# A layer of attention and routed experts: rows transposed by TensorE, routed results accumulated in DRAM

### What does this kernel compute?

```python
xn = layernorm(x)                        # x: 4 x 2048 rows x 2048, float32
q, k, v = xn @ Wq + bq, xn @ Wk + bk, xn @ Wv + bv        # 16 heads of 128
a = softmax(causal(q @ k.T / sqrt(2048))) @ v @ Wp + bp
h = relu(xn @ shared_w1 + b1)            # 2 shared experts of width 1408
out = xn + h @ shared_w2 + b2
s = sigmoid(xn @ centroids.T) + bias     # 16 routed experts, the best 4 of each row
g = s at the best 4, divided by their sum
out += sum over e of g[e] * (relu(xn @ w1[e] + b1[e]) @ w2[e] + b2[e])
return x + a + out
```

### What was edited?

- The rows' high and low parts are transposed by TensorE through PSUM, and copied out by ScalarE and VectorE. The row tiles stand in the plan (`head_groups`), with query groups and the tables between them. All 16 query weights are loaded at the start into the place of the routed weights; the preload of expert 0 is gone, and the first unit gathers its weights after the query groups have used that place.
- GpSimd computes x + xn for each own row tile into `acc_rows`, two DRAM tensors of a column half each. A unit's second product does columns 0 to 1023 first, then 1024 to 2047 (its weights are laid out so), and each half is scattered to the rows in DRAM with an addition in the DMA.
- A head's product with the values comes one step later in the plan. The fillers before the first unit are `LEAD` = 72 us by the plan's costs, after the head's groups, and the fillers are spread over the first 40 units (`BESIDE`); the rest runs after them.
- The last stage has 14 places for weights in place of 9, loads them as the last unit releases their place, reads `acc_rows` a quarter of the columns at a time, and adds each product once. The 32 gathers and their additions are gone. `hs` is loaded in parts during the attention, `outT` in four parts.

```diff
+def head_groups():
+
+    out = [("row", t) for t in range(5)]
+    q = [("q", h, tt) for tt in range(2) for h in range(H)]
+    for t in range(5, 9):
+        out += [q.pop(0), q.pop(0), ("row", t)]
+    out += [q.pop(0), q.pop(0), ("tb1",)] + [q.pop(0) for _ in range(4)] + [("sc",)]
+    for t in range(9, LCH + 1):
+        out += [q.pop(0), ("row", t)]
+    out += q[:4] + [("tb2",)] + q[4:]
+    return out
 def filler_groups():
     out = []
-    for h in range(0, H, 2):
-        out += [("q", h, 0), ("q", h + 1, 0), ("q", h, 1), ("q", h + 1, 1)]
     for g in range(4):
-        out += [("v", g, j) for j in range(LCH)]
+        for j in range(LCH):
+            out += [("fu",)] if (g, j) == (0, 4) else []
+            out.append(("v", g, j))
         out += [("k", h, half, s) for h in range(4 * g, 4 * g + 4) for half in range(2) for s in range(2)]
     out += [("s", fc, tt) for fc in range(NSF) for tt in range(2)]
-    for n in range(H * OWN + 2):
+    for n in range(H * OWN + 3):
         h, i = divmod(n, OWN)
         if n < H * OWN:
             chunks = [("qk", h, i, c) for c in range(nchunks(i))]
             out += chunks[:1]
-            out += [("nm",) + divmod(n - 1, OWN)] if n > 0 else []
+        out += [("nm",) + divmod(n - 1, OWN)] if 1 <= n <= H * OWN else []
+        if n >= 3 and (n - 3) % 2:
+            h3, i3 = divmod(n - 3, OWN)
+            out += [("av", h3, i3 // 2)]
+        if n < H * OWN:
             out += chunks[1:]
-        elif n == H * OWN:
-            out += [("nm", H - 1, OWN - 1)]
-        if n >= 2:
-            h, i = divmod(n - 2, OWN)
-            out += [("tp", h, i, b) for b in range((2 * i + 2 + 7) // 8)]
-            out += [("av", h, i // 2)] if i % 2 else []
+        if 2 <= n < H * OWN + 2:
+            h2, i2 = divmod(n - 2, OWN)
+            out += [("tp", h2, i2, b) for b in range((2 * i2 + 2 + 7) // 8)]
     return out
...
+        for k in range(FCH):
+            out.append(("y", u, k))
+            if k == 2:
+                out.append(("h", u, 1))
+            if u + 1 < NU and k in (6, 9):
+                out.append(("x", u + 1, 0 if k == 6 else 1))
...
-LEAD = 115.0
-
-TBL_AT, TOK_AT = 14, 30
+
+LEAD, BESIDE = 72.0, 40
 
 
 def plan():
     f, r = filler_groups(), routed_groups()
-    out, done = [], 0.0
-    while f and done < LEAD:
+    out, done = head_groups(), 0.0
+    while done < LEAD:
         done += cost(f[0])
         out.append(f.pop(0))
-    ft, rt = sum(map(cost, f)), sum(map(cost, r))
+    ft, rt = sum(map(cost, f)), sum(cost(g) for g in r if g[1] < BESIDE)
...
-    d_yd = nc.dram_tensor("y_rows", [128 * NU, DM], F32).ap()
+    d_acc = [nc.dram_tensor("acc_rows%d" % i, [OWN * 128, DM // 2], F32).ap() for i in range(2)]
...
+        def rows_hi(t):
+
+            if t == 0:
+                pe.wait_ge(sem["cen_v"], 2)
+            pe.wait_ge(sem["x_hi"], t + 1)
+            for b in range(2):
+                bank(b)
+                for dc in range(8):
+                    m = pe.transpose(psb[b][:, dc * 128:(dc + 1) * 128],
+                                     xnb[t % 2][:, (8 * b + dc) * 128:(8 * b + dc + 1) * 128], identb[:])
+                m.then_inc(sem[FULL[b]], mark(FULL[b], ("hi", t, b)))
+
+        def rows_lo(t):
+            pe.wait_ge(sem["x_lo"], t + 1)
+            for b in range(2):
+                bank(2 + b)
+                for dc in range(8):
+                    m = pe.transpose(psb[2 + b][:, dc * 128:(dc + 1) * 128],
+                                     lob[:, (8 * b + dc) * 128:(8 * b + dc + 1) * 128], identb[:])
+                m.then_inc(sem[FULL[2 + b]], mark(FULL[2 + b], ("lo", t, b)))
+
+        def router(t):
+            bank(4)
+            for b in range(2):
+                evicted(pe, b, ("hi", t, b))
             for dc in range(NCH):
-                pe.matmul(ps[b][:, 0:32], xTo[:, dc, t * 128:(t + 1) * 128], chl[:, dc, :],
+                pe.matmul(ps[4][:, 0:32], xTo[:, dc, t * 128:(t + 1) * 128], chl[:, dc, :],
                           start=(dc == 0), stop=False)
-            pe.wait_ge(sem["loT_in"], 16 * (t + 1))
+            for b in range(2):
+                evicted(pe, 2 + b, ("lo", t, b))
             for dc in range(NCH):
-                m = pe.matmul(ps[b][:, 0:16], lofm[:, dc, :], chl[:, dc, 0:16], start=False, stop=(dc == NCH - 1))
-            m.then_inc(sem[FULL[b]], mark(FULL[b], ("rt", t)))
-
-        def tables():
-
-            pe.wait_ge(sem["table_v"], at("table_v", "mask"))
-            bank(4)
-            pe.matmul(ps[4][:, 0:128], trb[:, 0:128], mskT[:], start=True, stop=True)
-            pe.matmul(ps[4][:, 128:256], trb[:, 128:256], mskT[:], start=True, stop=True).then_inc(
-                sem[FULL[4]], mark(FULL[4], "count"))
-            pe.wait_ge(sem["table_v"], at("table_v", "g6"))
-            bank(4)
-            for t in range(OWN):
-                m = pe.transpose(psb[4][0:114, t * 128:(t + 1) * 128], g6s[:, t, :], identb[:])
-            m.then_inc(sem[FULL[4]], mark(FULL[4], "g6"))
-
-        for gi, g in enumerate(PLAN):
+                m = pe.matmul(ps[4][:, 0:16], lofm[:, dc, :], chl[:, dc, 0:16], start=False, stop=(dc == NCH - 1))
+            m.then_inc(sem[FULL[4]], mark(FULL[4], ("rt", t)))
...
+                _, u, kk = g
+                pe.wait_ge(sem["w_in%d" % (11 + kk)], 16 * (u + 1))
+                for it in (2 * kk, 2 * kk + 1):
+                    half, fc = divmod(it, FCH)
+                    if it == 0:
+                        evicted(pe, 4, ("h", u, 0))
+                    if it == 8:
+                        evicted(pe, 4, ("h", u, 1))
+                    for q in (2 * half, 2 * half + 1):
+                        if fc == 0:
+                            bank(q)
+                        o = 11 * 2048 + it * 1024 + (q % 2) * 512
+                        m = pe.matmul(ps[q][:], hT[:, fc, :], W[:, o:o + 512], start=(fc == 0), stop=(fc == FCH - 1))
+                        if fc == FCH - 1:
+                            m.then_inc(sem[FULL[q]], mark(FULL[q], ("y", u, half)))
...
+                s = t - 1
+                dst = xTo if s < OWN else xTs
+                filled(ac, 0, ("hi", s, 0))
+                ac.activation(dst[:, 0:8, (s % 8) * 128:(s % 8) * 128 + 128],
+                              psb[0].rearrange("p (a c) -> p a c", a=8), AF.Copy).then_inc(sem[FREE[0]], 1)
+                if s < OWN:
+                    filled(ac, 2, ("lo", s, 0))
+                    if s >= 1:
+                        filled(ac, 4, ("rt", s - 1))
+                    ac.activation(lofm[:, 0:8, :], psb[2].rearrange("p (a c) -> p a c", a=8),
+                                  AF.Copy).then_inc(sem[FREE[2]], 1)
...
+                _, u, kk = g
+                half = kk // 10
                 if u >= 1:
-                    ac.wait_ge(sem["y_out"], 16 * u)
-                for q in (0, 2):
-                    filled(ac, q, ("y", u))
-                    ac.activation(ybuf[:, q * 512:(q + 1) * 512], ps[q][:], AF.Copy,
-                                  scale=gsl[:, u:u + 1]).then_inc(sem[FREE[q]], 1)
-        for t in range(OWN):
-            ac.wait_ge(sem["xa_in"], 16)
-            ac.wait_ge(sem["rstd1"], 1)
-            ac.activation(acc[:, t, :], acc[:, t, :], AF.Identity, scale=stab[:, OWN + t, 0:1],
-                          bias=stab[:, t, 1:2]).then_inc(sem["acc_a"], 1)
+                    ac.wait_ge(sem["y_out%d" % half], 16 * u)
+                filled(ac, 2 * half, ("y", u, half))
+                ac.activation(ybuf[:, half * 1024:half * 1024 + 512], ps[2 * half][:], AF.Copy,
+                              scale=gsl[:, u:u + 1]).then_inc(sem[FREE[2 * half]], 1)
...
-            ve.tensor_tensor(acc[:, t, :], acc[:, t, :], gth[n % 3][:], ALU.add).then_inc(sem["gadd"], 1)
-
-        def final_add(d):
+                ve.tensor_copy(bh[:], d_[:]).then_inc(sem["vstep"], step())
+
+        for d in range(4):
+            ve.wait_ge(sem["ad_in%d" % (d % 2)], 16 * (d // 2 + 1))
             for t in range(OWN):
                 filled(ve, t, ("c", d))
-                if d == 0:
-                    ve.wait_ge(sem["acc_a"], 1 + t)
-                if (t < 4 or d > 0):
-                    ve.wait_ge(sem["gadd"], TOPK * t + TOPK)
-                ve.tensor_tensor(acc[:, t, d * 512:(d + 1) * 512], acc[:, t, d * 512:(d + 1) * 512], ps[t][:],
-                                 ALU.add).then_inc(sem[FREE[t]], 1)
-
-        for n in range(16):
-            gather_add(n)
-        final_add(0)
-        for t in range(4, OWN):
-            evicted(ve, t, ("c", 0))
-        for n in range(16, 32):
-            gather_add(n)
-        for d in range(1, 4):
-            final_add(d)
-
-    b2h = alloc("b2h", [114, DM], BF16, off=WB + 65536 + 16384)
+                ve.tensor_tensor(accd[d % 2][:, t, :], accd[d % 2][:, t, :], ps[t][:], ALU.add).then_inc(
+                    sem[FREE[t]], 1)
...
+            elif j < H:
```

(215 more changed lines are left out.)

544 lines of the change are left out of this document (261 added, 283 removed), and 4 rows, old and new, of the table names.

### Where does the old version spend its time?

One profiled execution on the slowest core, in us unless ns is written; L12 is line 12 of the kernel. 1 busy time (PEld: TensorE's weight loads), 2 busy tenths in 40 slices (PEclk: granted clock), 3 DMA queues, 4 the chain that ended last, 5 costly groups with the idle time before them and its releaser, 6 DMA issues.

```text
span 3224.6 us, 39345 instructions; the slowest of 8 cores (3094.5 to 3224.6 us)
## 1 busy us (share of the span) xinstructions
PE 2371.9 (74%) x12768; PEld 1156.1 (36%) x12768; DVE 875.6 (27%) x1968; ACT 630.3 (20%) x1286; POOL 1210.4 (38%) x1270
## 2 busy tenths in 40 slices
PE   0035579988989989998978863777777677642988
PEld 0012234434434444444434432433434343321433
DVE  3323001111111111111110132555555555514411
ACT  2220111111111111111111131334343344301000
POOL 0002245545545554555544432343434344102200
PEclk9967789999989999999989987889999899976999
DMA  7981448799796796879999877191955112088962
GB/s 177 217 176 40 85 92 172 144 172 183 131 182 130 141 188 116 175 129 181 182 181 193 154 149 165 40 221 42 209 133 141 42 51 69 34 221 232 277 139 69
DMA packets 288330, 465.66 MB, mean 144 GB/s; under 512 B 167238, under 2 KB 184006, under 8 KB 274310
## 3 DMA queue, kind: packets, MB, share of 16 engines
q0 software_dynamic: 178608, 299.89, 52.4%
q1 hardware_dynamic: 109528, 163.24, 16.1%
HBM read 1336.57 MB, written 92.88 MB: 443 GB/s over the span
## 4 chain that ended last, share of the span: by engine, by line
PE 49%; DMA 18%; issue 9%; DVE 9%; another core or an unknown queue 6%; ACT 5%; SPq 3%; POOL 1%; DVEq 0%; ACTq 0%; POOLq 0%
DMA xg<-xn_rows,tokx 10%; PE ps L503 9%; PE ps L475 9%; PE ps L383 8%; PE ps L521 7%; PE ps L396 6%; PE ps L405 3%; DVE nmx L919 2%; PE ps L441 2%; ACT prob L640 2%; DVE prob L949 2%; SPq L1209 1%; DMA W<-wr,widx 1%; DMA gth<-y_rows,slot 1%
## 5 line engine op out<-in xcount | busy, mean ns | idle before, releaser
L1078 POOL DMA_INDIRECT W<-wr,widx x1034 | 1024.3, 991 | 1158.6 <-PE ps L503 465.1
L503 PE MATMUL ps<-W,hT 128*128 128x512 bf16 x2068 | 525.1, 395 | 10.8 <-issue 8.6
L475 PE MATMUL ps<-W,xgT 128*128 128x512 bf16 (+1 forms) x2256 | 529.5, 376 | 0.0
L383 PE MATMUL ps<-xTo,ring 128*128 128x512 bf16 x1024 | 248.3, 403 | 93.1 <-DMA ring<-wq 50.9
L475 PEld LDWEIGHTS ps<-W,xgT 128*128 128x128 bf16 x2256 | 224.9, 101 | 220.3 <-issue 32.4
L640 ACT ACTIVATE prob<-ps,nmx 128x512 bf16<-128x512 f32 (+1 forms) x320 | 205.4, 645 | 412.8 <-DVE nmx L919 345.2
L503 PEld LDWEIGHTS ps<-W,hT 128*128 128x128 bf16 x2068 | 200.2, 101 | 229.7 <-issue 48.2
L919 DVE TENSOR_REDUCE nmx<-ps 128x1 f32<-128x512 f32 (+1 forms) x320 | 194.8, 631 | 94.3 <-PE ps L417 45.6
L521 PE MATMUL ps<-wcr,hs 128*128 128x512 bf16 x704 | 164.2, 392 | 31.1 <-DMA wcr<-wc 17.6
L383 PEld LDWEIGHTS ps<-xTo,ring 128*128 128x128 bf16 x1024 | 104.2, 103 | 229.8 <-issue 125.3
L521 PE MATMUL ps<-wcr,outT 128*128 128x512 bf16 x512 | 113.3, 384 | 89.2 <-DMA outT<-od 89.2
(11 more groups left out here) (163 smaller groups left out, 2021.7 us busy)
## 6 DMA issues: line engine op xcount, KB each, us to landing
y_rows<-ybuf SPq DMA_DIRECT2D x47, 1024.0 KB
wcr<-wc POOLq DMA_DIRECT2D x36, 512.0 KB, 12.9
W<-wr,widx POOLq DMA_INDIRECT x1034
xst<-xin SPq DMA_DIRECT2D x16, 1024.0 KB, 7.3
W<-wr POOLq DMA_DIRECT2D x22, 512.0 KB
wsr<-ws POOLq DMA_DIRECT2D x22, 512.0 KB
ring<-wq POOLq DMA_DIRECT2D x16, 512.0 KB
wvb<-wv POOLq DMA_DIRECT2D x4, 2048.0 KB
```

The lines of the kernel that those rows point to most:

```text
L383: m = pe.matmul(ps[b][:], ring[r % 2][:, dc, :], src[:, dc, o:o + 512], start=(dc == 0), stop=(dc == NCH - 1))
L475: m = pe.matmul(ps[c][:, 0:w], xgT[:, dc, :], W[:, o:o + w], start=False, stop=(dc == NCH - 1))
L503: m = pe.matmul(ps[q][:], hT[:, fc, :], W[:, o:o + 512], start=(fc == 0), stop=(fc == FCH - 1))
L1078: po.indirect_dma_start(out=W[:, j * 2048:(j + 1) * 2048], out_offset=None, in_=d_wr[j], in_offset=bass.IndirectOffsetOnAxis(ap=widx[:, u: ...
```

### What were the times without the change?

| | before |
|---|---|
| time, median of 3 (lowest to highest) | 3298.37 us (3262.61 to 3299.07) |
| the profiled execution: its time, its span | 3226.11 us, 3224.6 us |
| span of the 8 cores | 3094.5 to 3224.6 us |
| granted clock of the cores, mean | 0.909 to 0.923 |
| PE, PEld busy | 2371.9 us (74%), 1156.1 us (36%) |
| DVE, ACT, POOL busy | 875.6, 630.3, 1210.4 us |
| DMA | 465.66 MB, mean 144 GB/s |

### What was expected?

TensorE was taken to bound most of the kernel, but not its two ends. Head 160 + values' product 45 - units alone 55 - scatters 30 + end 110 = 230 us, from 3298 to about 3070 us, range 2960 to 3190.

### Faster or slower?

Faster: a run takes 3.8% less time than it did.

| | before | after |
|---|---|---|
| time, median of 3 (lowest to highest) | 3298.37 us (3262.61 to 3299.07) | 3127.80 us (3119.44 to 3134.15) |
| ratio | | 0.962, 95% interval 0.950 to 0.975 |
| the profiled execution: its time, its span | 3226.11 us, 3224.6 us | 3127.80 us, 3126.2 us |
| span of the 8 cores | 3094.5 to 3224.6 us | 2922.8 to 3126.2 us |

The change makes the kernel 3.8% faster. Repeated beside seven runs of the kernel before, it gave 0.968 (0.960 to 0.977).

What follows compares the result with a forecast made beforehand.

Steps and rivals of the forecast that it cites:

- the head: Start of the kernel: rows and queries end near 240 us, routed work starts near 350; 160 us of gain counted.
- the values' product: Middle: coming one step later, its 94.6 us wait for the transposed probabilities should halve, a gain of 45 us.
- the units that run alone: Middle: the seven last units run without attention beside them and expose their own evictions, a loss of 55 us.
- The end: Last stage: 32 gathered rows and the 89.2 us wait for outT go, weights load ahead; 110 us of gain.
- The accumulating scatters: Middle: accumulating stores in the software queue cost perhaps 30 us, since transfers fill 0.82 of the engines there.
- The strongest way to the other side: Middle: 94 scatters, some 10 us each, make weights late at every expert; end near 3450 us; slower given 0.05.

### Why was the prediction right in direction and too high in size?

I forecast 3070 us (2960 to 3190) from 3298, a ratio of 0.931; measured were 3127.8 us and 0.962 (0.950 to 0.975). The time lies in the range, but the interval excludes the size of the gain, and each of its five terms is off, two of them by some 70 us or more. That the time fell in the range is partly luck: the head brought 140 us less than I counted, and the values' product and the units that run alone together about 125 us more. In the repeat the ratio was 0.968, and 0.968 of 3298 is 3193 us, just outside.

**The main cause of the measured gain is the later place of the values' product.** Done alone on the kernel before, it gives 0.968 (0.962 to 0.973); the whole change gave 0.968 (0.960 to 0.977) in its repeat on another chip. With that part alone taken back, the changed kernel took 3231 us at its lowest, against a median of 3227 before. The rest of the change, some hundred lines on every engine, nets nothing that can be measured in the kernel's time, which is that of the slowest core. It does net something on the others: over the executions behind the ratios the mean span of the eight cores fell from 3177 to 3029 us with the whole change and from 3162 to 3053 with the one part, so the rest is worth some 38 us there. Cores 1 and 3, the slowest in both profiles, end at 3111 and 3097 us with the whole change and at 3122 and 3115 with the one part, and no run tells what holds them.

I had given this part 45 of 230 us, by the step "its 94.6 us wait for the transposed probabilities should halve". TensorE's wait did halve (94.6 to 45.7 us on the slowest cores). But it was one side of a pair: VectorE takes its work in order, and its copy of each product stood before the row maxima and the scaling of the next rows. On core 4 that wait was 151.9 us in 64 waits before, and 16.7 us in 18 with the later place. With fewer stops the granted clock in the attention was 0.96 there in place of 0.92, and the same matmuls took 583 us in place of 626. The term was 110 to 120 us: 120 on core 4 between the first routed product and the last stage, 114 there as a mean over the cores, 109 in their mean span. That the place did it is shown both ways, by adding it alone and by taking it back alone; that most of it went through VectorE's order is argued from the waits. The Trainium skill, TensorE: Matmul & The Clock Gate, section Architectural detail: the array is 16× 32×32, not 1× 128×128, says that ScalarE's and VectorE's queues are strictly first in, first out. The trace agrees: nothing of VectorE passed the waiting copy in the 3.08 us before it.

**The head: the step that failed.** I forecast the routed work from about 350 us on and 160 us of gain. It starts at 454 to 498 us on the cores, against 416 to 460 before: on core 4 48 us later. 19 more projection groups are done by then (66 us), so of the 160 us about 20 are left. Two steps were wrong. First, I counted the query groups as filling the gaps between the row tiles, with both done near 240 us. They stand between the row tiles in ScalarE's order too: the chain of core 4 goes through two query groups (6.9 to 8.3 us), then the normalization of the next row, then its transposes, so row tiles 5 to 8 take 21 us each, where the kernel before took 16. In the end all 32 query groups are on that chain, 135 us of it, and the queries end at 350 us. Second, I let the first unit's 22 MB of weights be read right after the tables. The place of 16 of its 22 pieces holds the query weights, which are in use until 350 us, and the gather starts at 370 us, when VectorE copies the table of row numbers (landed at 319 us) behind the fourth value group. The stores of values and keys behind which the projections wait take 16 to 26 us while it runs. With 16 of the 22 pieces left out, which is not a kernel to keep, the routed work starts 33 us earlier on core 4, and the time was 0.952 (0.945 to 0.959) of the kernel before.

**The end: right in kind, 80 to 90 for 110 us.** The 32 gathers are gone and the wait for the attention's output fell from 89.2 to 17.3 us. The last stage takes 290 to 306 us on the cores in place of 377 to 394; on core 4 300, 16 us above the 284 that I took as its work. More than half of it is paid for elsewhere:

**The accumulating scatters: 50 for 30 us.** With plain stores in their place, and the old last stage, the middle is 50 us shorter on core 4 and the last stage 88 longer, and the kernel's ratio is 0.969 in place of 0.968, the same. The cost shows as waits: the next eviction of the result buffer waits for the scatters (208.9 and 192.5 us of waits on VectorE and ScalarE, 18 each), and no eviction waits for the plain stores. I had looked for the cost in the transfers. From 500 to 1700 us on core 4 the DMA engines were busy 0.86 of the time at 146 GB/s with the scatters and 0.83 at 153 GB/s with plain stores, so there is a difference in them too, but a small one. Whether a scatter lands late because it queues with the weights' gathers or because of its addition is not shown. The strongest way to the other side that I named, 10 us of transfer for each of 94 and an end near 3450 us, did not come.

**The units alone: nothing for 55 us.** With the fillers spread over all 47 units the middle took 2238 us on core 4, the same as with seven units alone, in a profile with a slightly lower clock (0.89 against 0.91). The packing lets the attention end earlier, so that its output is there for the last stage; without it 57.2 us of wait for it come back. In the time neither shows (0.969 and 0.968).

Sum on core 4, from the kernel before with the one part to the changed one: start 46 us later, middle 44 longer, last stage 76 shorter: 14 us to the bad. As means over the eight cores it is 42 later, 16 longer and 88 shorter: 30 us to the good. Of the middle, 50 us (48 as a mean) are the scatters'. With the 66 us of groups that were done ahead of it, it should have been shorter by more: about 60 us on core 4, and 35 as a mean, stay unexplained. Nothing that I ran tells whether these are the transfers (0.91 of the engines' time busy from 800 to 1600 us on the slowest core, 0.82 before), the other order within a unit, or TensorE's clock.

### What carries over to other kernels?

When a product waits for an operand, look at who waits for the product: an in-order engine with the copy of its result in front of its queue can turn TensorE's short wait into a stop of the whole chain, and here one step more between operand and product cost nothing that was seen. Work moved out of a last stage is gained only where its new place has slack; here of 80 us gained at the end 50 came back as buffer waits in the middle. Before interleaving two streams in an opening, write down the order on each engine and each buffer's next owner: here ScalarE's and VectorE's orders and the stores behind the first weights set the start, beside TensorE's own work. And when the time is that of the slowest core, look at the others too: 38 us on the average core did not reach it.

### What did the runs show of the hardware?

- An accumulating scatter of 512 KB took GpSimd 1.6 us to issue, a gather of a weight piece 0.99 us (1,614 and 993 ns); the 94 scatters are 152 us of GpSimd.
- Plain stores of 64 KB, issued from another engine, took 24 to 26 us while a 22 MB gather ran, and one took 17 us with 6 MB of it. The Trainium skill, DMA: Bandwidth & Descriptors, section SWDGE vs HWDGE vs iDMA, says that each DMA engine goes round between the queues of the two kinds. The trace agrees that stores pass during the gather, but such a store took about five times the 4 to 5 us that a 512 KB store of rows took in the head (medians).
